# Two square buffers instead of one, and TensorE waits for the square instead of the exponential

**Profile.** How to read it: one execution, slowest core, us unless ns; L and a number is a source line. 1 busy time by engine, 2 the same in 40 slices (tenths; PEclk the granted TensorE clock), 3 DMA queues, 4 the chain that set the end, 5 groups by cost and what they waited for, 6 DMA issues and landing times.

```text
span 6770.8 us, 58299 instructions; the slowest of 8 cores (6745.3 to 6770.8 us)
## 1 busy us (share of the span) xinstructions
PE 2600.8 (38%) x10905; PEld 1120.0 (17%) x11098; DVE 3880.1 (57%) x8760; ACT 2053.7 (30%) x4067; POOL 3.2 (0%) x13
## 2 busy tenths in 40 slices
PE   0066546644132230377002555522222222222288
PEld 0022212221010010133001222211111111111133
DVE  0500231023577868722996777758888888888522
ACT  0133223322223222222222344323333333333211
POOL 0000000000000000000000000000000000000000
PEclk9988767877565665688556677766665556565599
DMA  9410010001311111100113222231111011111255
GB/s 105 132 43 20 24 47 32 22 25 47 78 37 43 36 36 43 37 22 25 59 43 85 81 93 91 81 96 44 44 44 36 37 44 44 44 44 43 65 182 185
DMA packets 227699, 396.08 MB, mean 58 GB/s; under 512 B 147861, under 2 KB 147989, under 8 KB 217626
## 3 DMA queue, kind: packets, MB, share of 16 engines
q1 hardware_dynamic: 226778, 375.57, 16.9%
q0 software_dynamic: 576, 16.78, 2.2%
HBM read 246.44 MB, written 145.33 MB: 58 GB/s over the span
## 4 chain that ended last, share of the span: by engine, by line
PE 31%; issue 26%; DVE 21%; ACT 12%; SPq 5%; DMA 4%; DVEq 1%; ACTq 0%
PE gps L1080 5%; PE ups L1134 5%; PE kvg_ps L394 4%; PE c1ps L924 3%; PE d_ps L1236 3%; SPq L195 2%; PE c2ps L952 2%; PE q_ps L443 2%; PE prA L588 2%; DVE gld L1146 1%; DMA hln<-hqT_h 1%; PE xp4t L1166 1%; PE prB L588 1%; DMA xa<-x 1%; ACT hqf L1172 1%
## 5 line engine op out<-in xcount | busy, mean ns | idle before, releaser
L1166 PE MATMUL xp4t<-ident_b,hq 128*128 128x128 bf16 x704 | 178.9, 261 | 1308.7 <-ACT hqf L1172 1260.3
L363 DVE SCALAR_TENSOR_TENSOR xn<-xn,rstd_all,rep_s 128x1024 bf16<-128x1024 f32 x32 | 41.1, 1284 | 693.5 <-ACT xn L352 693.5
L1134 PE MATMUL ups<-wquT,xqu 128*128 128x512 bf16 (+1 forms) x1504 | 357.8, 404 | 84.3 <-DMA xqu<-xqT_h 40.5
L904 PE MATMUL xp2t<-ident_b,xn 128*128 128x128 bf16 x256 | 64.8, 265 | 827.2 <-DVE xn L892 428.4
L1080 PE MATMUL gps<-wqgT,xqf 128*128 128x512 bf16 (+1 forms) x1504 | 362.8, 408 | 31.6 <-ACT xqf L1069 31.6
L1062 PE MATMUL xp3t<-ident_b,xq 128*128 128x128 bf16 x256 | 67.9, 265 | 766.5 <-DVE xq L729 737.2
L690 ACT ACTIVATE qb_sgn<-qb_u 128x704 f32<-128x704 f32 x128 | 101.1, 790 | 839.0 <-DVE qb_u L683 838.2
L1236 PE MATMUL d_ps<-wqdT,hln 128*128 128x512 bf16 x1379 | 311.4, 384 | 74.0 <-DMA hln<-hqT_h 69.2
L1146 DVE TENSOR_TENSOR gld<-gld,up 128x2816 f32<-128x2816 f32 x32 | 99.0, 3092 | 382.7 <-ACT up L1143 382.7
L394 PE MATMUL kvg_ps<-qkvT,fmsup 128*128 128x512 bf16 x992 | 303.9, 471 | 29.7 <-ACT fmsup L378 25.0
L1166 PEld LDWEIGHTS xp4t<-ident_b,hq 128*128 128x128 bf16 x704 | 73.3, 104 | 1412.2 <-issue 1411.4
(11 more groups left out here) (243 smaller groups left out, 6729.9 us busy)
## 6 DMA issues: line engine op xcount, KB each, us to landing
xa<-x SPq DMA_DIRECT2D x160, 512.0 KB, 3.5
gate_h<-gate SPq DMA_DIRECT2D x32, 1408.0 KB, 5.7
gld<-gate_h SPq DMA_DIRECT2D x32, 1408.0 KB, 6.7
hqT_h<-hqf SPq DMA_DIRECT2D x32, 704.0 KB, 3.8
hln<-hqT_h SPq DMA_DIRECT2D x32, 704.0 KB, 5.4
out<-otl SPq DMA_DIRECT2D x32, 512.0 KB, 3.0
winw<-L_ffn_w_gate SPq DMA_DIRECT2D x22, 512.0 KB, 3.3
winw<-L_ffn_w_up SPq DMA_DIRECT2D x22, 512.0 KB, 3.4
```

The lines of the kernel that those rows point to most:

```text
L1134: S.add("pe", lambda pe, b=b, ic=ic, cgo=cgo, cgw=cgw, cgi=cgi: pe.matmul(u_ps[cgi % 4][:, 0:cgw], xqu[b][:, P * ic:P * (ic + 1)], wquT[:, ...
L1166: S.add("pe", lambda pe, b=b, ic=ic: pe.transpose(xp4_ps[ic % 2], hq[b][:, P * ic:P * (ic + 1)], ident_b[:]), waits=tw, inc="PE", ev="a2_t ...
```

**Old kernel.**

- measured time, median of 2 runs: 6783.77 us (6781.11 to 6786.42)
- the profiled execution: time: 6772.41 us
- the profiled execution: span of its slowest core: 6770.8 us
- PE, DVE, ACT busy: 2600.8 us, 3880.1 us, 2053.7 us
- mean granted TensorE clock of the core: 0.693
- the q matmuls (L443) start: 421.9 to 1420.3 us

**Computes.**

```python
xn = layernorm(x)
# attention block: the part where the change acts
n1 = rmsnorm(xn, scale1)
q, k, v = split(n1 @ qkv_w.T)          # 16 heads of 64
phi = lambda t: exp(-0.5 * t * t)
q, k = phi(q), phi(k)
kv = einsum('bhnd,bhne->bhde', k, v)
z = 1 / (einsum('bhnd,bhd->bhn', q, k.sum(2)) + 1e-6)
y = xn + gamma * (einsum('bhnd,bhde,bhn->bhne', q, kv, z) @ proj_w.T + proj_b)
s = y + gamma * (gelu(rmsnorm(y, scale2) @ conv1_w.T + conv1_b) @ conv2_w.T + conv2_b)
# a feed-forward block with FP4-rounded operands, on xn
g = silu(fp4lin(silu(fp4lin(xn, w_gate)) * fp4lin(xn, w_up), w_down))
out = x + s * g
```

**Modification.**

`sq_s` becomes two buffers. Each square sets an event of its own. TensorE's wait before a later k/v group on the same bank, and before the next q chunk, is for the square's event instead of the exponential's. The drain between square and exponential is replaced by ScalarE's wait for the square's event, and squares wait for the exponential that last read their buffer. The q chunks now use the two square buffers in turn; `q_ps` stays one bank.

```diff
             sq_s0 = e1(nc.sbuf_tensor("sqs0", [P, 512], F32))
-            sq_s = [sq_s0, sq_s0]
+            sq_s1 = e1(nc.sbuf_tensor("sqs1", [P, 512], F32))
+            sq_s = [sq_s0, sq_s1]
...
                                     else:
-                                        mw = ["a_kvev%d_%d" % (t, gg - 2)]
+                                        mw = ["a_ksq%d_%d" % (t, gg - 2)]
...
                             if gg < 2:
-                                war = (S.gev("a_kvev%d_1" % (t - 1), "SC") if gg == 0
-                                       else S.gev("a_kvev%d_0" % t, "SC"))
+                                war = (S.gev("a_qev%d_%d" % (t - 1, 6 + gg), "SC")
+                                       if (t - 1) % 4 == 3 else
+                                       S.gev("a_kvev%d_%d" % (t - 1, gg), "SC"))
                                 S.add("sc", lambda sc, gg=gg: sc.activation(
                                     sq_s[gg][:], kvg_ps[gg % 2][:], AF.Square),
                                     waits=["a_kv%d_%d" % (t, gg), war,
-                                           S.gev("a_kvmm%d" % (t - 2), "PE")], inc="SC")
-                                S.add("sc", lambda sc: sc.drain())
+                                           S.gev("a_kvmm%d" % (t - 2), "PE")], inc="SC",
+                                    ev="a_ksq%d_%d" % (t, gg))
                                 S.add("sc", lambda sc, b=b, gg=gg: sc.activation(
                                     kphi[b][:, 512 * gg:512 * (gg + 1)], sq_s[gg][:],
                                     AF.Exp, scale=-0.5),
+                                    waits=["a_ksq%d_%d" % (t, gg)],
                                     inc="SC", ev="a_kvev%d_%d" % (t, gg))
...
                                     if ic == 0 and qc >= 1:
-                                        mw = ["a_qev%d_%d" % (t, qc - 1)]
+                                        mw = [S.gev("a_qsq%d_%d" % (t, qc - 1), "SC")]
                                     elif ic == 0 and qc == 0:
-                                        mw = [S.gev("a_qev%d_7" % (t - 4), "SC")]
+                                        mw = [S.gev("a_qsq%d_7" % (t - 4), "SC")]
...
+                                qwar = (["a_kvev%d_%d" % (t, qc)] if qc < 2 else
+                                        [S.gev("a_qev%d_%d" % (t, qc - 2), "SC")])
                                 S.add("sc", lambda sc, qc=qc: sc.activation(
-                                    sq_s[0][:], q_ps[0][:], AF.Square),
-                                    waits=["a_q%d_%d" % (t, qc)], inc="SC")
-                                S.add("sc", lambda sc: sc.drain())
+                                    sq_s[qc % 2][:], q_ps[0][:], AF.Square),
+                                    waits=["a_q%d_%d" % (t, qc)] + qwar, inc="SC",
+                                    ev="a_qsq%d_%d" % (t, qc))
                                 S.add("sc", lambda sc, qc=qc, tt=tt: sc.activation(
                                     phi_q[:, 2048 * qc + 512 * (tt // 4):
                                           2048 * qc + 512 * (tt // 4) + 512],
-                                    sq_s[0][:], AF.Exp, scale=-0.5),
+                                    sq_s[qc % 2][:], AF.Exp, scale=-0.5),
+                                    waits=["a_qsq%d_%d" % (t, qc)],
                                     inc="SC", ev="a_qev%d_%d" % (t, qc))
```

**Forecast.** The prediction took the q chunks' time as set by one ring through TensorE and ScalarE, 3.43 us a turn. 56 x (0.71 - 0.05) = 37 us, less 1 us, gave 6783.8 - 36 = 6748 us, range 6728 to 6774 us.

**Effect.** Run time went down by 0.65%.

The changed kernel takes 6747.91 us (median of 29 runs), the kernel before 6800.69 us in the same measurement (28 runs). In some executions of either kernel the cores of one half of the chip, or of both, have a lower granted clock and take longer; both medians are of all executions, while the ratio of the two kernels, 0.9935 with a 95% interval of 0.9911 to 0.996, leaves out those that this made much longer. Of 6800.69 us that ratio is 44 us less, between 27 and 60 us. The predicted saving of 36 us lies in the interval. That the time comes so close to the predicted 6748 us is luck: the prediction started from 6783.8 us, the kernel before took 6800.69 us here, and the two medians differ by 53 us.

A forecast was written before the change was run, and what follows sets the result against it.

The forecast's parts named there:

- predicted saving of 36 us: Whole kernel: 37 us from 56 q chunks, less 1 us at eight last chunks, taking 6783.8 to 6748 us.
- The size of a turn: One q chunk to the next, 3.43 us: exponential and the step before it fall out, 0.71 us, less 0.05.
- a second wait ahead of the square: ScalarE, before each q square: one more wait instruction, put at 0.05 us.
- Nothing for the k half: k/v groups: same edit worth nothing, since TensorE's waits there are for fmsup and none for kphi.
- q ring: q chunks through TensorE and ScalarE: eight matmuls 1.90 us, square 0.60, exponential 0.64, then the same bank again; 3.43 us.
- The saving stays to the end: Stages behind the q chunks: they follow one another, so what is saved moves everything behind forward, 6783.8 - 36 = 6748 us.
- A term that was wrong, and small: Eight last q chunks, exponential before the next tile on ScalarE: second wait replacing the drain may give back 1 us.
- The rival, that a denser ring would draw a slower clock: q matmuls at 0.45 us instead of 0.24: 64 chunks lose 107 us, kernel 6854 us; slower by over 2%, chance 0.02.

**Why the prediction was right.**

**The main cause is TensorE's wait before each q chunk.** All q chunks of a group of rows go through one PSUM bank, one chunk a turn. Before, TensorE took the bank back after the exponential; the bank had been free since the square, 0.71 us earlier, because the exponential reads the square's buffer and not the bank. With that wait alone changed, in the kernel before with its one buffer and its drains, the turn fell from 3.43 to 2.78 us and the time by 32 us (ratio 0.9953, 0.9929 to 0.9978). With all of the change but that wait, the turn was 3.50 us and the time did not move (ratio 1.0001, 0.9975 to 1.0028). The whole change measured 44 us less (27 to 60).

**The size of a turn.** Forecast was that 0.71 us fall out of each of 56 turns and that a second wait ahead of the square gives back 0.05. The trace shows 3.43 - 2.78 = 0.65 us saved per turn, 36 us in 56, and the second wait at 0.06 us.

**Nothing for the k half: right only without the q wait.** Forecast was that the k half is worth nothing, because TensorE never waited for a k exponential there, and the sum had no term for what a denser q ring does to the k/v tiles behind it. Both left something out, and the two nearly cancel, which is luck. Every fourth tile of the stage ends with a q group (eight q chunks), the three between have k/v groups alone. The table has the parts of the stage, in us: the six tiles with a q group that have a tile of their sequence behind them, the 18 k/v tiles behind those, and the time from the first to the last q matmul.

| kernel | 6 tiles with a q group | 18 k/v tiles | first to last q matmul |
|---|---|---|---|
| before (core 4) | 270.3 | 303.1 | 998.4 |
| the q wait alone (core 0) | 242.9 | 309.5 | 969.9 |
| all but the q wait (core 4) | 273.7 | 299.5 | 998.8 |
| the whole change (its second profiled execution, core 4) | 243.6 | 302.8 | 963.1 |

With the q wait alone the k/v tiles became 6.4 us longer, so that of some 36 us from the turns 28.5 were left. With the rest of the change on top they are 6.7 us shorter again, and the stage saves 35.3 us. The rest without the q wait also shortens them, by 3.6 us, and its longer turns make the tiles with a q group 3.4 us longer. So the q wait is worth 28.5 us of the 35.3 in this stage, and what came with it 6.8. Which part of the rest does it (the second buffer, the wait in place of the drain, or the k half) was not tried; TensorE's wait for `fmsup` ahead of the k/v groups is not it (24.9 us in 32 places against 25.0). The times of the whole kernel, 32 and 44 us less, fit this, but their intervals are too wide to show it.

**The saving stays to the end.** Forecast was that stages behind move forward whole. On core 4, in a second profiled execution of the changed kernel that kept the q matmuls of this core at full clock, the MLP started 34.5 us earlier, the gate product 34.8, the down product 41.3, and the span was 37.2 us shorter.

**A term that was wrong, and small.** Forecast was 1 us lost at the last chunk of each group of rows, where the exponential still stands ahead of the next tile's work on ScalarE, by the wait in place of the drain. The chain shows 0.09 us from the square's end to the exponential there, against 0.08 with the drain: about 0.1 us over all eight.

**The rival, that a denser ring would draw a slower clock, did not come for q's matmuls.** On cores 4 to 7 of the second profiled execution of the changed kernel eight matmuls still take 1.90 us, and in the changed ring the granted clock is 1.00, as before. A weaker form of it did come, in the k/v tiles behind the ring: with the q wait alone, most of those that had a granted clock of 0.80 before had 0.70, and the 18 tiles took 6.4 us more. A longer gap did what the rival feared of a shorter one. With the exponential done twice, TensorE stood 2.27 us instead of 1.55 us between chunks, the granted clock over a q group fell from 1.00 to 0.69, and the kernel became 125 us slower where TensorE's longer waits are 40 us. The Trainium skill, "TensorE: Matmul & The Clock Gate", section "Loop structure matters more than you think", says in a loop sketch that copying the result out of PSUM doesn't break TensorE's clock, and that the next matmuls follow at once. With this single bank they don't follow at once. With waits of 1.55 us before the change and 0.92 after it the trace agrees with the page all the same, with a granted clock of 1.00; with waits of 2.27 us the clock was lost in just that place, with 0.69.

**What stays open.** Why the k/v tiles behind one q group go one way and behind the next the other was not tried. In the changed kernel two tiles behind the first group (451.6 to 486 us, core 4) had a granted clock of 0.70, where it was 0.80 before (core 4, 457.5 to 491.5 us), and a tile there takes 17.1 us instead of 16.8. Behind the third group the tiles take 15.5, 16.3 and 16.6 us at 0.78 to 0.79; with the q wait alone they take 17.4, 17.1 and 17.1 us there at 0.70 to 0.71, and most of the 6.7 us lie in this place, in both sequences.

The rows for this are VectorE's timeline: each line is the start of a tile's normalisation, so the distance of two starts is a tile. First the kernel before, core 4:

```profile
397.89 1.28 DVE L363 SCALAR_TENSOR_TENSOR xn<-xn,rstd_all,rep_s 128x1024 bf16<-128x1024 f32 x1 [15.95 <-ACT xn L352]
442.92 1.28 DVE L363 SCALAR_TENSOR_TENSOR xn<-xn,rstd_all,rep_s 128x1024 bf16<-128x1024 f32 x1 [43.75 <-ACT xn L352]
...
634.16 1.28 DVE L363 SCALAR_TENSOR_TENSOR xn<-xn,rstd_all,rep_s 128x1024 bf16<-128x1024 f32 x1 [43.88 <-ACT xn L352]
...
684.60 1.28 DVE L363 SCALAR_TENSOR_TENSOR xn<-xn,rstd_all,rep_s 128x1024 bf16<-128x1024 f32 x1 [15.62 <-ACT xn L352]
```

The q wait alone, core 0:

```profile
622.48 1.28 DVE L363 SCALAR_TENSOR_TENSOR xn<-xn,rstd_all,rep_s 128x1024 bf16<-128x1024 f32 x1 [39.19 <-ACT xn L352]
...
674.05 1.28 DVE L363 SCALAR_TENSOR_TENSOR xn<-xn,rstd_all,rep_s 128x1024 bf16<-128x1024 f32 x1 [15.76 <-ACT xn L352]
```

The second profile of the changed kernel, core 4:

```profile
396.26 1.28 DVE L364 SCALAR_TENSOR_TENSOR xn<-xn,rstd_all,rep_s 128x1024 bf16<-128x1024 f32 x1 [15.42 <-ACT xn L353]
436.55 1.28 DVE L364 SCALAR_TENSOR_TENSOR xn<-xn,rstd_all,rep_s 128x1024 bf16<-128x1024 f32 x1 [39.01 <-ACT xn L353]
453.86 1.29 DVE L364 SCALAR_TENSOR_TENSOR xn<-xn,rstd_all,rep_s 128x1024 bf16<-128x1024 f32 x1 [16.02 <-ACT xn L353]
470.97 1.28 DVE L364 SCALAR_TENSOR_TENSOR xn<-xn,rstd_all,rep_s 128x1024 bf16<-128x1024 f32 x1 [15.82 <-ACT xn L353]
...
620.92 1.28 DVE L364 SCALAR_TENSOR_TENSOR xn<-xn,rstd_all,rep_s 128x1024 bf16<-128x1024 f32 x1 [39.32 <-ACT xn L353]
636.45 1.28 DVE L364 SCALAR_TENSOR_TENSOR xn<-xn,rstd_all,rep_s 128x1024 bf16<-128x1024 f32 x1 [14.24 <-ACT xn L353]
652.76 1.28 DVE L364 SCALAR_TENSOR_TENSOR xn<-xn,rstd_all,rep_s 128x1024 bf16<-128x1024 f32 x1 [15.03 <-ACT xn L353]
669.37 1.28 DVE L364 SCALAR_TENSOR_TENSOR xn<-xn,rstd_all,rep_s 128x1024 bf16<-128x1024 f32 x1 [15.32 <-ACT xn L353]
```

The tile that holds a q group lasts 436.55 - 396.26 = 40.29 us, where it lasted 442.92 - 397.89 = 45.03 us in the kernel before on the same core: 4.7 us, of which seven turns of 0.65 us are 4.6. The tile from 453.86 to 470.97 lasts 17.11 us, the one from 636.45 to 652.76 lasts 16.31. The three tiles behind the third group last 684.60 - 634.16 = 50.44 us before, 674.05 - 622.48 = 51.57 us with the q wait alone and 669.37 - 620.92 = 48.45 us with the whole change.

From the first to the last q matmul (TensorE's line for `q_ps` in the kernel before, with the q wait alone, with all but the q wait, with the whole change; the same cores):

```profile
L443 PE MATMUL q_ps<-fmsup,qkvT x512: 376/379/379, 414.3 to 1412.7; 128*128 128x512 bf16 x171
...
L443 PE MATMUL q_ps<-fmsup,qkvT x512: 376/379/380, 414.0 to 1383.9; 128*128 128x512 bf16 x171
...
L446 PE MATMUL q_ps<-fmsup,qkvT x504: 376/379/379, 418.9 to 1417.7; 128*128 128x512 bf16 x168
...
L446 PE MATMUL q_ps<-fmsup,qkvT x504: 376/379/379, 412.4 to 1375.5; 128*128 128x512 bf16 x168
```

The three numbers after the count are the shortest, median and longest matmul in ns; some matmul records are missing from the traces.

**What to carry to other kernels.**

When a chain of matmul groups shares one PSUM bank, look which instruction is the last to read the bank, and let TensorE wait for that one and no later link; the gain in the ring is the length of the later links times the number of turns, and can be read from the chain of waits before anything is built. It is not the gain of the stage: look also at the granted clock and the length of what runs behind the ring, which here took back 6.4 us of 36 with that wait alone. The rest of the change, the k half among it, brought nothing without the q wait and 6.8 us with it, which no wait of TensorE in the trace of before would have told. Before lengthening such a ring, look at the granted clock in it: what is added may cost more than its own length.

**What was not expected of the hardware.**

- A gap between bursts of matmuls that grew from 1.55 to 2.27 us took the granted clock over a q group from 1.00 to 0.69, and chunks of eight matmuls from 1.90 us to as much as 3.58 us. Of 108 us that the stage grew by on core 4 (first to last q matmul, 998.4 to 1106.7 us), 40 us are TensorE's longer waits and 64 us its slower matmuls.
- A denser ring of q was followed in most groups by a lower granted clock in the k/v tiles behind it (0.70 against 0.80). With the q wait alone that is 6.4 us over 18 tiles, some 0.36 us a tile; with the whole change the tiles behind the third group of a sequence are faster than before instead (48.45 us for three against 50.44).
